# Window starts of a sorted edge list: from a matmul in PSUM to a scatter through HBM

**Profile.** The page is one execution under the profiler, slowest core; times in us unless marked ns, Lnnn a source line. Parts: engine busy times, 40 slices in busy tenths (PEclk is TensorE's granted clock), DMA queues, the critical chain, the costliest instruction groups (busy, mean ns, idle before and its releaser), DMA issues.

```text
span 1219.6 us, 27394 instructions
## 1 busy us (share of the span) xinstructions
PE 880.1 (72%) x8672; PEld 516.0 (42%) x8672; DVE 824.7 (68%) x1624; ACT 532.1 (44%) x1111; POOL 758.6 (62%) x716
## 2 busy tenths in 40 slices
PE   0001499898899999498750988888888888888721
PEld 0001244343344444243430665555555566655511
DVE  6899899999899999894030566566655655555521
ACT  0001388786688887485220343333333333333300
POOL 1200186384388888374567777777777777777731
PEclk9999999999899999698575899999999999999955
DMA  8100266565466776264124887777776777777620
GB/s 270 27 1 29 67 208 211 174 209 182 153 208 208 225 225 214 82 209 166 13 13 69 245 237 207 209 216 213 216 218 197 218 217 212 222 213 213 173 59 6
DMA packets 126248, 202.93 MB, mean 166 GB/s; under 512 B 27437, under 2 KB 40592, under 8 KB 126096
## 3 DMA queue, kind: packets, MB, share of 16 engines
q1 hardware_dynamic: 103186, 182.30, 44.9%
q0 software_dynamic: 22112, 19.74, 11.0%
q10 hardware_dynamic: 896, 0.20, 0.1%
HBM read 114.65 MB, written 87.50 MB: 166 GB/s over the span
## 4 chain that ended last, share of the span: by engine, by line
PE 38%; POOL 26%; DVE 14%; issue 13%; DMA 6%; ACT 2%; SPq 0%; DVEq 0%; ACTq 0%; POOLq 0%
POOL shared L673 21%; PE bank_pair L1348 10%; PE bank_pair L1354 8%; PE bank_pair L1325 5%; PE bank_pair L1342 4%; POOL out_dram L678 3%; DMA shared<-table,idx 3%; PE bank_pair L1335 2%; PE bank_pair L1402 2%; DVE shared L932 1%; PE bank_pair L1390 1%; DVE shared L930 1%; PE bank_pair L1370 1%; POOL shared L633 1%; PE bank_pair L1394 1%
## 5 line engine op out<-in xcount | busy, mean ns | idle before, releaser
L673 POOL DMA_INDIRECT shared<-table,idx x392 | 393.4, 1004 | 126.7 <-issue 112.5
L628 POOL TENSOR_TENSOR n_xh<-nx,n_row 128x512 f32<-128x512 f32 x98 | 125.5, 1280 | 200.7 <-DVE hot L1148 179.1
L1209 DVE TENSOR_TENSOR shared<-bank_pair,shared 128x256 f32<-128x256 f32 x98 | 41.6, 424 | 186.6 <-ACT shared L826 186.5
L744 ACT ACTIVATE n_hid<-bank_pair,b1c 128x512 f32<-128x512 f32 x196 | 133.7, 683 | 35.8 <-PE bank_pair L1354 35.8
L1348 PE MATMUL bank_pair<-n_hid,w2d 128*64 128x512 f32 x392 | 147.1, 632 | 0.3 <-ACT n_hid L744 0.3
L822 ACT COPY shared<-bank_pair 128x512 f32<-128x512 f32 x98 | 57.4, 586 | 200.2 <-PE bank_pair L1394 199.1
L1390 PE MATMUL bank_pair<-shared 128*64 128x64 f32 x1568 | 116.8, 230 | 18.0 <-DVE shared L1190 13.1
L1354 PE MATMUL bank_pair<-n_hT,w1s 64*128 64x512 f32 x392 | 113.8, 658 | 12.3 <-ACT n_hT L759 12.3
L1390 PEld LDWEIGHTS bank_pair<-shared 128*64 128x64 f32 x1568 | 103.3, 143 | 27.0 <-issue 18.5
L1407 PE MATMUL bank_pair<-shared,w1x 128*128 128x512 f32 x196 | 110.6, 647 | 0.7 <-ACT shared L822 0.7
L1402 PE MATMUL bank_pair<-w2d,shared 128*128 128x64 f32 x784 | 110.2, 284 | 0.0
(11 more groups left out here) (302 smaller groups left out, 1611.2 us busy)
## 6 DMA issues: line engine op xcount, KB each, us to landing
shared<-table SPq DMA_DIRECT2D x99, 288.0 KB, 2.9
table<-n_row SPq DMA_DIRECT2D x98, 288.0 KB, 3.1
out_dram<-shared SPq DMA_DIRECT2D x99, 256.0 KB, 2.0
nx<-in_x_dram SPq DMA_DIRECT2D x98, 256.0 KB, 2.9
out_dram<-n_out SPq DMA_DIRECT2D x98, 256.0 KB, 2.0
shared<-out_dram SPq DMA_DIRECT2D x98, 256.0 KB
shared<-window_dst SPq DMA_DIRECT2D x98, 128.0 KB
shared<-table,idx POOLq DMA_INDIRECT x392
```

What stands on the lines that cost most here:

```text
L628: nc.gpsimd.tensor_tensor(n_xh[t % BB][:].rearrange("p (i o) d -> p i (o d)", o=2), nx[t % BB][:].rearrange("p (i o) d -> p i (o d)", o=2) ...
L673: pool.indirect_dma_start(out=rows[t % GB][:, i, :], out_offset=None, in_=T_words, in_offset=bass.IndirectOffsetOnAxis(ap=idx[:, i, t:t + ...
L744: nc.scalar.activation(n_hid[:, half], N_HID[half][:], ACT.Relu, bias=b1c[:]).then_inc(n_hid_set, 1)
```

**Starting point.**

| | before |
|---|---|
| runs, us | 1221.77, 1219.11, 1221.71 (median 1221.71) |
| the profiled execution | 1221.77 us, span 1219.6 us |
| PE / DVE / ACT / POOL busy | 72% / 68% / 44% / 62% |
| mean granted TensorE clock | 0.916 |
| chain that ended last | PE 38%, POOL 26%, DVE 14%, issue 13%, DMA 6%, ACT 2% |
| preparation | about the first 132 us, the rest is the node stage, the edge stage and a short end |

**Reference program.**

```
N, D, H, E = 100000, 64, 128, 150000          # 25000 random edges both ways, and a loop (v, v) per node
h = maximum(layernorm(x), 0)                   # 100000 x 64
i, j = src, dst
m_ij = relu(concat([h[i], h[j]]) @ W1 + b1) @ W2 + b2
m_ji = relu(concat([h[j], h[i]]) @ W1 + b1) @ W2 + b2
out = x + h + segment_sum(m_ij, i, N) + segment_sum(m_ji, j, N)
```

**Patch.** The starts no longer go through TensorE. A table `starts` in HBM is filled with E (no window). VectorE turns each of the 8 codes of a lane into an address, the window number, or a spare place above 1024 where the lane has no such code, or where the list isn't sorted. Eight indirect scatters of GpSimd (one place per lane each) write the places there, one direct transfer brings the table back as `start_at`, VectorE sets the first entry to 0, and the gathers follow. So that an unsorted list can't send places astray, the count of falls in `dst` is now made ahead of the codes and summed over the lanes by one matmul. The masks `in_chunk` and `in_rank` are gone.

```diff
+    starts = nc.dram_tensor("starts", [2 * 1024, 1], I32).ap()
 ...
 @block.sync
+            sp.wait_ge(far_set, 1)
+            sp.dma_start(starts[0:1024, :].rearrange("(p n) e -> p (n e)", p=P), far_start[:]).then_inc(far_set, 16)
 ...
+            sp.wait_ge(start_put, 16 * 8)
+            sp.dma_start(start_at[0:NCH, :], starts[0:NW, :].rearrange("(p n) e -> p (n e)", p=NCH)).then_inc(start_in, 16)
             sp.wait_ge(fields_set, 1)
 ...
 @block.gpsimd
+            nc.gpsimd.memset(far_start[:], E).then_inc(far_set, 1)
 ...
-            nc.gpsimd.iota(chunk_no[:], [[1, NCH]], base=0, channel_multiplier=0,
-            nc.gpsimd.iota(win_no[:], [[1, R]], base=0, channel_multiplier=R,
+            nc.gpsimd.iota(code_spare[:], [[1, 8]], base=1024, channel_multiplier=8,
 ...
+            pool.wait_ge(code_set, 1)
+            pool.wait_ge(far_set, 17)
+            for i in range(8):
+                pool.indirect_dma_start(
+                    out=starts[:, :], out_offset=bass.IndirectOffsetOnAxis(ap=code_to_i[:, i:i + 1], axis=0),
+                    in_=code_at[:, i:i + 1], in_offset=None).then_inc(start_put, 16)
             pool.wait_ge(runs_set, 1)
             pool.wait_ge(list_stored, 32)
 ...
 @block.vector
             step(vec.copy_predicated(kept_word, keep, word))
+            step(vec.tensor_tensor(falls, d_raw, d_next, ALU.is_gt))
+            step(vec.tensor_reduce(counts[:, 1:2], falls, AX.X, ALU.add))
 ...
             step(vec.tensor_scalar(code_at[:], code_col[:], lane_first[:], None, ALU.add))
-            step(vec.tensor_scalar(code_is[:], codes[:], 0.0, None, ALU.is_gt))
-            step(vec.tensor_tensor(code_value[:], code_at[:], code_is[:], ALU.mult))
-            step(vec.tensor_scalar(code_chunk[:], code_win[:], 3, None, ALU.logical_shift_right))
-            step(vec.tensor_scalar(code_rank[:], code_win[:], R - 1, None, ALU.bitwise_and))
-            step(vec.tensor_tensor(in_chunk[:], each(code_chunk[:], NCH), chunk_no[:].unsqueeze(1).to_broadcast([P, 8, NCH]), ALU.is_equal))
-            step(vec.tensor_tensor(in_rank[:], each(code_rank[:], R), eight[:].unsqueeze(1).to_broadcast([P, 8, R]), ALU.is_equal))
-            vec.tensor_tensor(in_rank[:], in_rank[:], each(code_value[:], R), ALU.mult).then_inc(code_set, 1)
-            step(vec.tensor_scalar(past_end[:], win_no[:], float(LAST_WIN), float(E), ALU.is_gt, ALU.mult))
-            dve.wait_ge(starts_made, 1)
-            vec.scalar_tensor_tensor(out=start_at[0:NCH, :], in0=bank[5][0:NCH, 0:R], scalar=float(E), in1=past_end[0:NCH, :],
-                                     op0=ALU.min, op1=ALU.max).then_inc(runs_set, 1)
-
-            step(vec.tensor_tensor(falls, d_raw, d_next, ALU.is_gt))
-            step(vec.tensor_reduce(counts[:, 1:2], falls, AX.X, ALU.add))
+            dve.wait_ge(falls_summed, 1)
+            step(vec.tensor_scalar(is_sorted[:], bank[5][:, 0:1], 0.0, None, ALU.is_equal))
+            step(vec.tensor_scalar(code_is[:], codes[:], 0.0, is_sorted[:], ALU.is_gt, ALU.mult))
+            step(vec.tensor_tensor(code_to[:], code_win[:], code_spare[:], ALU.subtract))
+            step(vec.tensor_tensor(code_to[:], code_to[:], code_is[:], ALU.mult))
+            vec.tensor_tensor(code_to_i[:], code_to[:], code_spare[:], ALU.add).then_inc(code_set, 1)
+
 ...                                            # counts, weights, b2s as before
+            dve.wait_ge(start_in, 16)
+            vec.memset(start_at[0:1, 0:1], 0).then_inc(runs_set, 1)
             dve.wait_ge(runs_in, 16 * R)
 ...
 @block.tensor
-            pe.wait_ge(code_set, 1)
-            for i in range(8):
-                last = mm(bank[5][0:NCH, 0:R], in_chunk[:, i, :], in_rank[:, i, :], start=(i == 0), stop=(i == 7))
-            last.then_inc(starts_made, 1)
+            pe.wait_ge(prep, FALLS)
+            mm(bank[5][:, 0:1], ones[:], counts[:, 1:2], start=True, stop=True).then_inc(falls_summed, 1)
```

More of the change, by code:

```diff
@@ L113, in gnn_layer @@
         zero = sb("zero", [P, R * ROW])
-        chunk_no = sb("chunk_no", [P, NCH])
-        win_no = sb("win_no", [P, R])
-        past_end = sb("past_end", [P, R])
+        far_start = sb("far_start", [P, R], I32)
         idx = sb("idx", [P, TILES, NCH], I32)
@@ L130, in gnn_layer @@
         wanted = sb("wanted", [P, 5])
+        is_sorted = sb("is_sorted", [P, 1])
         is_wanted = sb("is_wanted", [P, 6])
@@ L158, in gnn_layer @@
         code_is = sb("code_is", [P, 8])
[L159 to L163, removed]
+        code_spare = sb("code_spare", [P, 8])
+        code_to = sb("code_to", [P, 8])
+        code_to_i = sb("code_to_i", [P, 8], I32)
         start_at = sb("start_at", [P, R], I32)
@@ L316, in gnn_layer @@
         words_zeroed = sem("words_zeroed")
+        far_set = sem("far_set")
         prep = sem("prep")
@@ L320, in gnn_layer @@
         code_set = sem("code_set")
-        starts_made = sem("starts_made")
+        start_put = sem("start_put")
+        start_in = sem("start_in")
         runs_set = sem("runs_set")
@@ L334, in gnn_layer @@
         over_summed = sem("over_summed")
+        falls_summed = sem("falls_summed")
         counts_summed = sem("counts_summed")
@@ L426, in gnn_layer @@
         f_pool_steps = sem("f_pool_steps")
-        ALL_CONSTS = 16
+        ALL_CONSTS = 15
         ALL_WEIGHTS = 16 * 8
@@ L603, in _ @@
                            allow_small_or_imprecise_dtypes=True).then_inc(consts, 1)
-            nc.gpsimd.iota(chunk_no[:], [[1, NCH]], base=0, channel_multiplier=0,
-                           allow_small_or_imprecise_dtypes=True).then_inc(consts, 1)
-            nc.gpsimd.iota(win_no[:], [[1, R]], base=0, channel_multiplier=R,
+            nc.gpsimd.iota(code_spare[:], [[1, 8]], base=1024, channel_multiplier=8,
                            allow_small_or_imprecise_dtypes=True).then_inc(consts, 1)
@@ L868, in _ @@
             assert done[0] == LISTED
+            step(vec.tensor_tensor(falls, d_raw, d_next, ALU.is_gt))
+            step(vec.tensor_reduce(counts[:, 1:2], falls, AX.X, ALU.add))
+            assert done[0] == FALLS
             step(vec.tensor_scalar(low, d_raw, 7, None, ALU.logical_shift_right))
@@ L1451 @@
 LISTED = 7
-FIELDED = 94
+FALLS = 9
+FIELDED = 91
 EQUALS = 18
-W_SET = 49
+W_SET = 46
 F_STEPS = 13
```

**Estimate beforehand.** The preparation's serial chain was taken to hold up everything, its shift reaching the end whole: 2.8 + 1.4 + 13.2 + 2.4 - 5.9 = 13.9 us, or 12.9, giving 1235.0 us, range 1231.0 to 1239.5.

**After the run.** Change in run time: +0.72%.

The changed kernel took 1228.88 us (median of 6 runs, 1225.19 to 1235.14), the kernel before 1220.88 us (6 runs, 1219.11 to 1221.77). The ratio is 1.0072, 95% interval 1.0042 to 1.0100: slower. The profiled execution took 1232.12 us with a span of 1230.4 us, at a mean granted TensorE clock of 0.917.

The account below looks back on a forecast made before the run.

Parts of the forecast that it names:

- the first transfer's 2.0 us: Preparation, GpSimd: the first gather took 2.0 us against 1.0 for others; the first scatter was assumed to take the same.
- nothing later gives the shift back: Node and edge stages: neither can begin before the preparation chain ends, so its shift reaches the kernel's end whole.
- the rival: Later stages: a late start gives some 2 us back, about 1229 us; posed with the follow-up runs, no chance stated.
- the eight scatters and their landing, 13.2 us: Preparation, GpSimd: last scatter issued 10.0 us after the first and landing 3.2 us later, 13.2 us added.
- the gathers afterwards take as long as before, or 1.0 us less: Preparation, eight gathers: unchanged, or 1.0 us back if the first gather's 2.0 us belongs to the first indirect transfer only.
- the load back and the restart, 2.4 us: Preparation, after the scatters: direct load lands in 2.0 us, plus 0.4 for issue wait, memset and GpSimd's start.
- The two passes ahead of the codes: Preparation, VectorE: falls pass and its sum, 1.4 us each over 1172 columns, add 2.8 us to the chain.
- from the codes to the first indirect transfer: Preparation: 5.9 us of masks, matmuls and handing over removed, 1.4 us of small steps and handing over added.
- the sum of 13.9 us: Whole preparation chain: 2.8 + 1.4 + 13.2 + 2.4 - 5.9 us added; 12.9 us if the gathers win 1.0.

**Why the prediction was wrong in size.**

It forecast 1235.0 us (1231.0 to 1239.5) and the kernel took 1228.88 us. That it would be slower, through a longer serial chain ahead of everything else, was right; the size was not, and one cost in the sum, the first transfer's 2.0 us, was laid to the wrong thing.

**Main cause of the measured outcome.** The window starts (for each window, the place in the list where it begins) sit on one serial chain that everything waits for. The change replaces 5.9 us on it (from the end of `code_at` at 24.5 us to the first gather at 30.38: masks, eight matmuls of 2.8 us, one copy) by 14.6 us (27.3 to 41.88: five small VectorE steps, eight scatters and their landing, a load back), and moves a 2.8 us pass onto it; the gathers win 1.2 us. The decode begins 10.3 us later in the trace, and the whole rest of the kernel moves with it. The largest piece of the new chain is GpSimd's issue of eight scatters one after the other, 9.1 us from the first start to the last (28.66 to 37.80). With the guard for an unsorted list left out (the pass that counts falls put back behind the codes, no sum over the lanes) and scatters and load back kept, the kernel still took 8.1 us more than before; a delay of 10.1 us made by eight unused gathers in the kernel before cost 10.8 us.

**Step: nothing later gives the shift back.** Right. Four kernels were timed beside the kernel before: the one with the falls pass alone moved, the changed one without the guard, the one with eight unused gathers, and the changed one, this one twice. Their decodes begin 1.9, 8.3, 10.1 and 10.3 to 10.4 us later than before, and their medians were 1.1, 8.1, 10.8, and 8.0 and 10.65 us above it. All 11 timed runs of the changed kernel have a mean of 1229.7 us, all 21 of the kernel before, of the same two comparisons, 1219.8 us: 9.9 us. A straight line through all 53 timed runs of the five kernels gives 1.00 us of time for each us of delay at the decode, 95% interval 0.88 to 1.12. So the rival, that a late start meets the later stages otherwise and gives some 2 us back, is not needed and is unlikely; at most 1.3 of 10.3 us could come back within that interval. The 8.0 us of the first comparison lies 2 us under the shift of the chain; runs of one kernel differ by several us, and two traces of the changed kernel that agree to 0.2 us at the start of the edge stage differ by 3.9 us at the end. What makes the later stages differ from one execution to another was not studied, and neither was whether the changed kernel's runs really spread more than those of before (10 us and 2.7 in the first comparison, 7 us and 7 in the second).

**Step: the eight scatters and their landing, 13.2 us.** This is the step that failed, the most mis-sized term of the sum: it measured 11.3 us. The prediction gave the first scatter the first gather's 2.0 us and the last one a landing of 3.2 us, taken from an accumulating scatter of rows at the kernel's end. The first took 1.17 us, and the last had landed 2.12 us after its start. A scatter cost GpSimd as much as a gather (0.96 to 0.98 us, 0.30 between two); that part held. The Trainium skill, page "DMA: Bandwidth & Descriptors", section "Anatomy of one DMA — SWDGE (gpsimd) path", puts the fixed cost of one transfer that GpSimd issues at about 2.0 us; the trace agrees, with 2.12 us for 128 places of 4 bytes. The gathers of 1 KB a lane landed 2.7 us after they began.

**Step: the gathers afterwards take as long as before, or 1.0 us less.** They took 1.2 us less (11.63 us against 12.82), 1.0 of it at the first gather (0.99 us for 2.00). The prediction left open why the first gather before took 2.00 us, and summed as if it would again. The runs gave the reason. A VectorE pass with two inputs over 1172 columns ran beside it. Where that pass overlapped the second gather instead, the first took 1.18 us and the second 1.74; where it overlapped the first scatter, that one took 2.03 us in place of 1.17. A one-input reduce of the same length beside the first gather did no harm. In the edge stage of the kernel before, 42 gathers that began inside two other passes with two SBUF inputs were all stretched, and none of 38 beside passes with one input in PSUM. So the pass moved ahead of the codes costs 2.8 us on the chain and gives back 0.8 us at the first gather and 0.1 at the others: 1.9 us at the decode, as the kernel with that part alone showed (45.08 against 43.20). The Trainium skill, page "GPSIMD Engine Reference", section "Key points", says that GpSimd shares its SBUF interfaces with VectorE and contends with its instructions that have two SBUF inputs; the traces agree, with a stretch of 0.75 to 0.86 us for overlaps of 0.9 to 1.0 us.

**Step: the load back and the restart, 2.4 us.** 1.94 us: the small load was there after 1.47 us, not 2.0.

**Steps that held.** The two passes ahead of the codes cost 2.8 us on the chain (2.81), and from the codes to the first indirect transfer the new way is 4.5 us shorter (1.60 us against 6.13).

Together the sum of 13.9 us was 3.6 too high: 1.9 for the scatters, 0.5 for the load back, 1.2 for the gathers. The forecast, 1235.0 us, took 13.3 us (the middle of 12.9 and 13.9, about) on 1221.7, and so lay 6.1 us above 1228.88: 3.0 us are the chain (13.3 against 10.3), 2.3 us the median of the first comparison (8.0 against 10.3), and 0.8 us the kernel before, which measured 1220.88 us there. An error of the chain's 3.0 us alone would have left the time at 1232.0 us, and the other 3.1 us alone at 1231.9, both inside the stated range. That both fell the same way is chance; that the chain was put 3.6 us too high is not. The range began at 1231.0 us, a shift of 9.3 us, which left little room for what runs differ by.

**What to carry to other kernels.**

Before a small table is sent through HBM while a serial chain waits for it, add up every transfer on the way. Here eight scatters were issued 1.3 us apart (9.1 us from the first to the last), the last one took 2.1 us to land, and the load back and restart 1.9 us, where masks and eight tiny matmuls did the same in 5.9 us. The number of indirect transfers weighed more than the way to HBM and back; what fewer of them would cost was not tried. When a duration is borrowed from a row, look at what runs beside it: the first of eight equal transfers was twice as long as the others for a VectorE pass that overlapped it, and the change moved that pass. A range for a kernel whose runs differ by several us must hold that spread besides the error of the sum.

**What the runs showed of the hardware.**

A VectorE pass with two SBUF inputs held up the indirect transfer that GpSimd began while the pass ran. Beside a pass of 1172 columns a first gather took 2.00 us and a first scatter 2.03 in place of 1.17 to 1.18, and a second gather 1.74 in place of 0.99, while the pass itself kept its 1.37 to 1.38 us. In each case the transfer lasted until 0.9 to 1.05 us after the pass ended: 32.38 and 31.33 us in the kernel before, 27.77 and 26.72 in the changed kernel without the guard, 33.58 and 32.72 where a one-input sum was put ahead of the pass. In the edge stage of the kernel before, 42 of 42 gathers that began inside such passes (0.69 us, and 1.16 to 1.21 us long, float32) ended 0.81 to 0.83 us after them, and took 1.17 to 1.98 us in place of 0.94. Passes with one input in PSUM left 38 gathers at 0.94 to 0.95 us. Gathers that began within 0.03 us of the start of a 0.41 us pass with two SBUF inputs took 0.97 us, so not every such meeting holds a transfer up; which do was not studied further.

A scatter of 4 bytes a lane to HBM occupied GpSimd as long as a gather of 1 KB a lane, some 0.97 us.
